# Each load of a weight ring issued as two DMAs of 64 partitions, on an 8-core convolution and attention kernel

**Trace summary.** The page is one execution under the profiler, slowest core; times in us unless marked ns, Lnnn a source line. Parts: engine busy times, 40 slices in busy tenths (PEclk is TensorE's granted clock), DMA queues, the critical chain, the costliest instruction groups (busy, mean ns, idle before and its releaser), DMA issues.

```text
span 437.8 us, 7573 instructions; the slowest of 8 cores (431.5 to 437.8 us)
## 1 busy us (share of the span) xinstructions
PE 391.5 (89%) x3068; PEld 266.3 (61%) x3068; DVE 226.7 (52%) x480; ACT 138.1 (32%) x383; POOL 43.3 (10%) x80
## 2 busy tenths in 40 slices
PE   2888699999999999999999989939787977997997
PEld 1764596775776766867767758538643733563354
DVE  3689828808719348177194372873454153233232
ACT  1528715306123142042241321522352152150121
POOL 7810000000000000000000000700304002002000
PEclk9968888988888889888888899868798986996999
DMA  7999999999999999999999999999999999999950
GB/s 191 340 344 341 307 328 335 341 325 323 331 342 339 313 341 323 347 314 336 338 334 318 339 319 336 324 333 337 331 333 338 327 343 316 287 339 322 327 187 22
DMA packets 36194, 138.03 MB, mean 315 GB/s; under 512 B 4000, under 2 KB 5440, under 8 KB 35648
## 3 DMA queue, kind: packets, MB, share of 16 engines
q1 hardware_dynamic: 36096, 137.54, 95.3%
q10 hardware_dynamic: 64, 0.02, 0.0%
HBM read 136.49 MB, written 1.05 MB: 314 GB/s over the span
## 4 chain that ended last, share of the span: by engine, by line
PE 61%; DMA 21%; DVE 13%; ACT 4%; issue 1%; SPq 0%; ACTq 0%; DVEq 0%
PE pb L704 24%; DMA out_ring<-in_wout_w 15%; PE pb L764 12%; PE pb L887 4%; DVE acc L1315 4%; DMA ring<-in_w_k 4%; PE pb L923 4%; PE pb L875 4%; PE pb L735 2%; DMA taps_in<-in_wc 2%; PE pb L940 1%; PE pb L755 1%; PE pb L809 1%; PE pb L917 1%; PE pb L741 1%; DVE xc L1272 1%
## 5 line engine op out<-in xcount | busy, mean ns | idle before, releaser
L764 PE MATMUL pb<-ring,xs 128*32 128x256 f32 x1024 | 75.1, 433 | 0.0
L1315 DVE SCALAR_TENSOR_TENSOR acc<-vT,consts,acc 128x528 f32<-128x528 f32 (+1 forms) x64 | 56.6, 884 | 1.7
L887 PE MATMUL pb<-out_ring,wfT 128*32 128x320 f32 x512 | 43.2, 470 | 12.2 <-DMA out_ring<-in_wout_w 12.2
L1303 DVE TENSOR_REDUCE st<-pb 80x4 f32<-80x512 f32 x8 | 5.5, 687 | 89.0 <-PE pb L735 89.0
L764 PEld LDWEIGHTS pb<-ring,xs 128*32 128x32 f32 x1024 | 31.3, 119 | 27.6 <-issue 6.8
L704 PE MATMUL pb<-fl_hi,w_hi 128*128 128x512 f32 (+1 forms) x176 | 44.5, 399 | 3.9 <-ACT fl_hi L1034 2.2
L704 PE MATMUL pb<-fl_lo,w_hi 128*128 128x512 f32 (+1 forms) x176 | 43.3, 393 | 3.6 <-DVE fl_lo L1287 3.6
L704 PE MATMUL pb<-fl_hi,ring_lo 128*128 128x512 f32 (+1 forms) x192 | 45.4, 382 | 0.0
L704 PEld LDWEIGHTS pb<-fl_hi,w_hi 128*128 128x128 f32 x176 | 32.1, 206 | 17.6 <-issue 8.2
L704 PEld LDWEIGHTS pb<-fl_hi,ring_lo 128*128 128x128 f32 x192 | 36.6, 206 | 5.3
L704 PEld LDWEIGHTS pb<-fl_lo,w_hi 128*128 128x128 f32 x176 | 34.1, 209 | 9.0 <-DVE fl_lo L1287 4.1
(11 more groups left out here) (208 smaller groups left out, 540.2 us busy)
## 6 DMA issues: line engine op xcount, KB each, us to landing
ring<-in_wv_w SPq DMA_DIRECT2D x128, 512.0 KB, 18.5
out_ring<-in_wout_w SPq DMA_DIRECT2D x64, 640.0 KB, 14.1
ring<-in_wqk_w SPq DMA_DIRECT2D x16, 512.0 KB, 17.6
ring<-in_w_k SPq DMA_DIRECT2D x8, 512.0 KB, 17.5
ring<-in_w_q SPq DMA_DIRECT2D x8, 512.0 KB, 17.5
ring<-in_w_v SPq DMA_DIRECT2D x8, 512.0 KB, 16.0
out_p<-in_wout_p SPq DMA_DIRECT2D x4, 1024.0 KB, 13.8
x_sb<-in_x SPq DMA_DIRECT2D x4, 512.0 KB, 8.2
```

The source lines that it names most:

```text
L764: ins = mm(banks[B_WV][WT * j:WT * j + WT, 0:256], xs[:, q % (2 * PER_HEAD), :], w[:, 256 * j:256 * j + 256], start=q == 0, stop=q == WVW - 1)
L887: ins = mm(banks[B_OW[i % 2]][WT * j:WT * j + WT, 0:OCOLS], wfT[:, (h % 2) * 4 + h // 2, :], w[:, OCOLS * j:OCOLS * j + OCOLS], start=h == ...
L1315: done(v.scalar_tensor_tensor(out=fo, in0=fi, scalar=consts[:, DWP + t:DWP + t + 1], in1=fo, op0=ALU.mult, op1=ALU.add))
```

**Old kernel.**

| what | value |
|---|---|
| time, median of 3 runs | 442.0 us (441.24 to 442.96) |
| the profiled execution: its own time / its span | 439.6 us / 437.8 us |
| spans of the 8 cores | 431.5 to 437.8 us |
| PE busy | 391.5 us (89%) |
| DVE / ACT / POOL busy | 226.7 / 138.1 / 43.3 us |
| DMA queue q1 | 36096 packets, 137.54 MB, 95.3% of 16 engines' span |
| mean DMA rate over the span | 315 GB/s |
| ring loads of `Wv_w`, issue to landing, median | 18.5 us |

**Reference program.**

```python
# x: (32, 16, 64, 64) float32
xf = patches of x (8x8 pixels x 16 channels = 1024 features)      # 4 windows x 16 patches
fl = _ln(xf, pn_g, pn_b)
pw = _attn(fl, Wqk_p, 128)                 # 8 heads; Wqk_p (1024, 2048)
pv = _heads(fl @ Wv_p)                     # Wv_p (1024, 1024)
pf = pw @ pv + _dwconv(pv, conv_p_w, conv_p_b, 4)
pf = _merge(pf) @ Wout_p                   # (1024, 1024)
ww = _attn(_ln(pooled), Wqk_w, 128)        # windows; Wqk_w (1024, 2048)
wv = _heads(_ln(xw, wn_g, wn_b) @ Wv_w)    # Wv_w (16384, 1024): 64 MB
wf = nds @ wv + _dwconv(wv, conv_w_w, conv_w_b, 2)
wf = _merge(wf) @ Wout_w                   # (1024, 16384)
y = diag_scaled * pf + wf + x              # back to (32, 16, 64, 64)
out = conv3x3(relu(conv3x3(y, w1, b1)), w2, b2) + y
```

**Modification.** Each ring load is issued as two `dma_start` calls, the first for partitions 0 to 63, the second for 64 to 127. Each adds 16 to the slot's semaphore, so a full load now adds 32, and both waits on ring slots ask for 32 per use of the slot. The slots, the order of the loads, their bytes, the wait on `s_used` ahead of a load, and the loads of `out_ring` and `out_p` are as before.

```diff
+PARTITION_HALVES = [slice(0, P // 2), slice(P // 2, P)]
@@ ring_load (SyncE)
                 src = a[name][k]
-                sp.dma_start(ring[:, n % RING, 0:src.shape[1]], src).then_inc(s_slot[n % RING], 16)
+                for part in PARTITION_HALVES:
+                    sp.dma_start(ring[part, n % RING, 0:src.shape[1]], src[part, :]).then_inc(s_slot[n % RING], 16)
@@ loaded (TensorE)
                 n = PLACE[what]
-                pe.wait_ge(s_slot[n % RING], 16 * (n // RING + 1))
+                pe.wait_ge(s_slot[n % RING], 32 * (n // RING + 1))
                 return ring[:, n % RING, :]
@@ split_high (ScalarE)
                 n, slot, hi = split_slot(which, h)
-                act.wait_ge(s_slot[slot], 16 * (PLACE[which, h] // RING + 1))
+                act.wait_ge(s_slot[slot], 32 * (PLACE[which, h] // RING + 1))
```

**Outcome.** New time over old: 1.181, so slower.

The changed kernel takes 521.0 us (median, 516.85 to 529.96) against 442.0 us: 79 us more. The ratio of the fast executions (516.85 and 520.47 us after), with the slow ones left out, is 1.181 with a 95% interval of 1.172 to 1.191. The profiled execution took 520.47 us, its span is 518.6 us.

The account below looks back on a forecast made before the run. The prediction took DMA bytes and rate in the ring stage to bound the kernel, with TensorE almost level. About 8 us of fixed cost for 176 added DMAs, entered as 7, gave 442 + 7 = 449 us, 438 to 476 in 8 cases of 10.

Parts of the forecast that it names:

- What bounds the kernel: Ring stage: DMA bytes and rate set the end, DMA slightly behind TensorE; what the ring's loads lose, the kernel loses.
- how much rate a half costs: Ring loads: a half writes only half of the partitions, so some rate may go where engines run in step; little allowed.
- the full loss: Ring: two half transfers serialize at about 218 GB/s, ring 423 us, kernel near 587 us; chance one in twenty.
- The whole sum: Whole kernel: 442 + 7 = 449 us, the 7 us being the predicted cost of the change.
- Fixed cost of a DMA: Completion and start of the added ring DMAs: about 0.05 us each, 8 us for 176, estimated from 334 against 332 GB/s.
- Issue: SyncE, ring loads: 0.93 us a load back to back; if a half takes half of that, nothing changes.
- The count of loads: Ring: 176 loads, 92.3 MB, at 332 GB/s 278 us, 1.58 us a load.

**Why the prediction was wrong.**

**The cause.** The forecast was 449 us, 438 to 476; the kernel took 521.0 us against 442.0. The main cause is that a DMA to partitions 0 to 63, or to 64 to 127, writes to one side only, and one side took in about 165 to 187 GB/s, where both together took in 332 (an estimate from the rates below). In the ring stage the rate fell from 332 to 249 GB/s on the slowest core with all 16 engines busy, and the 88.1 MB of the ring took 84 us longer. Split into even and odd partitions instead, with the same count and size of DMAs, the kernel took 447.9 us; with the half tiles read in the very same way but written to even and odd partitions, 441.0 us. With 124 of the 168 ring loads reduced to partitions 0 to 63 alone the rate was 191 GB/s on the slowest core, 217 on the one that finished first, and the engines full; with partitions 32 to 95 alone it was 225 GB/s at a share of 0.74, and TensorE set the pace. In the kernel with 0 to 63 alone 86% of the ring's bytes go to that side (its other loads are whole), which gives the 165 to 187 GB/s. That it is the ports on the way into SBUF that are shared is inferred; shown is that it hangs on the written partitions.

**What bounds the kernel: right.** The forecast said that bytes and rate set the end, and that what the ring loses in rate the kernel loses. The ring lost 84 us, the kernel 79.

**The failed step: how much rate a half costs.** The forecast's words were "where the engines run in step some rate may go there; I allow little", and it gave the full loss one chance in twenty, as the engines "should drift apart and work on both halves at once". The whole sum was to be 7 us, and the term that was left at almost nothing measured over 70. The engines do run apart: the 32 completions of one load came 3.1 to 6.1 us apart (medians of the cores, 66 to 220 us), while half a load takes 1.05 us at 249 GB/s. But they did so before the change as well (2.6 to 4.1 us), and it does not save the rate: cores 0 and 3 of the changed kernel have the same 3.6 us, at 321 and 254 GB/s. The rate of the cores went from 249 to 321 GB/s in one execution of one program, and what makes a core lucky is open. The time is that of the slowest of 8 cores, so the luck of single cores (425.1 and 449.1 us) counts for nothing. A mechanism that hangs on chance overlap has to be priced at its bad end.

**The full loss: its ground was right, its size too large.** The forecast gave one chance in twenty to a loss in which a half reaches 218 GB/s and the kernel takes 587 us. The Trainium skill, "SBUF — State Buffer", section "Door 1: The DMA port swizzle (why `[64,N]` ≈ `[32,N]`)", says that partitions 0 to 63 reach only 8 of the 16 ports and that bit 6 of the partition number picks the side. The trace agrees in kind: loads cut to partitions 32 to 95 were free of the loss, and loads cut to 0 to 63 were not. The 587 us that 218 GB/s, that section's figure for 64 partitions, gave were too high by 66, as 449 was too low by 72, and here the measured 249 to 321 GB/s of the changed kernel decide. The same page's section "Can I just issue two DMAs to hit both halves?" says that two such transfers serialize, and that only one transfer spanning all 128 partitions reaches all ports. The measurements differ from it in both: two one-sided DMAs per load together reached 321 GB/s on core 0, well above the 165 to 187 of one side, and a single DMA to partitions 32 to 95 ran without the loss.

**Fixed cost of a DMA: small, as forecast.** The 0.05 us read from the 334 against 332 GB/s gave 8 us (the sum then took 7). The kernel with even and odd partitions was 7.7 us slower than the one before, and the one that read half tiles and wrote to even and odd ones 0.8 us, in a single run. So the term is 8 us or less, and that the first of the two came so near to it is in part luck.

**Issue: right that it does not matter, wrong in its rule.** The forecast let half a load take half of the 0.93 us. It took 0.60 us with even and odd partitions (in the changed kernel 0.60 us on core 0, 0.87 us on core 6), and a quarter of a load 0.59 us. Two of 0.60 us are 1.19 us, still under the 1.58 us that a load's bytes take; with four DMAs per load, each of every fourth partition, the issue set the pace, and the kernel took 606.4 us.

**The count of loads: wrong, without effect.** The forecast had 176 loads and 92.3 MB where there are 168 and 88.1 MB. With them its 278 us of ring become 265, and its 587 us 581.

**What stays open.** The loss does not go by the share of one-sided bytes. With a middle piece and two outer ones, half of the bytes two-sided, the kernel took 516.9 us; with 80 of 168 loads split, 545.0 us, more than with all of them. In that last kernel the whole loads took 25.5 us to land, 18.5 us before the change, so they wait too. A thought that no run here tests is that a high half no longer follows each low one in time to fill the other side. Open, too, is what held the rate at 332 GB/s before the change, when one core later reached 387 GB/s, and partitions 64 to 127 alone were not run.

**What to carry to other kernels.**

Where the DMA rate sets the pace, let every large DMA into SBUF write to both sides of partition 64: whole tiles, or if a tile must be split, even and odd partitions (1.3% here) or columns (3.3%). A range such as 32 to 95 is as good by itself, but not if the rest of the tile then comes as 0 to 31 and 96 to 127 (516.9 us). Splitting only about half of the loads by halves is no harmless half measure. And before splitting loads, compare the issues per load (here about 0.6 us for 64 partitions and for 32 alike) with the time that the load's bytes take.

**What the runs showed of the hardware that was not expected.**

- A DMA share near 1 says little of the rate: 332 GB/s at a share of 1.00, 387 at 1.00 on one core late in its run, 249 at 1.04, and 191 at 1.04 where most loads were cut to partitions 0 to 63.
- A mix is no better than the pure form: with every second slot's loads split the cores ran at 232 to 252 GB/s and took 529 to 531 us on average over the cores, with all of them split at 249 to 321 GB/s and 488 to 494 us.
- The same program on 8 cores spread from 425.1 to 518.6 us in one execution with one-sided pieces, and from 431.5 to 437.8 us without them.
- An issue took SyncE, in the median, 0.93 us for 128 partitions right behind other issues (0.33 us behind a pause), 0.60 us for 64 even or odd partitions and 0.59 us for 32.
